# Layer 1 experts as three float32r products, with split weights in a ring of three

**Profiler page.** How to read it: one execution, slowest core, us unless ns; L and a number is a source line. 1 busy time by engine, 2 the same in 40 slices (tenths; PEclk the granted TensorE clock), 3 DMA queues, 4 the chain that set the end, 5 groups by cost and what they waited for, 6 DMA issues and landing times. The chain is left out here.

```text
span 1038.5 us, 15007 instructions
## 1 busy us (share of the span) xinstructions
PE 862.4 (83%) x4608; PEld 501.1 (48%) x4608; DVE 575.7 (55%) x1269; ACT 406.5 (39%) x686; POOL 312.1 (30%) x250
## 2 busy tenths in 40 slices
PE   4779999937998897999888856269999999999973
PEld 3665665611223344434434545136666656666642
DVE  7445788429787866777774333624434433443337
ACT  2134566614554567466557604002222222222210
POOL 2013666544000140151015013033433443333231
PEclk9899899965998999998998868579999999999985
DMA  9403355566221233443303304799633445433364
GB/s 272 119 21 122 105 184 196 177 174 173 63 83 42 82 108 105 159 118 112 133 21 113 112 21 151 205 253 286 160 93 89 102 106 115 87 87 93 72 170 144
DMA packets 158626, 130.53 MB, mean 126 GB/s; under 512 B 64145, under 2 KB 140193, under 8 KB 158561
## 3 DMA queue, kind: packets, MB, share of 16 engines
q1 hardware_dynamic: 151408, 110.15, 36.9%
q0 software_dynamic: 7152, 19.54, 6.7%
HBM read 83.63 MB, written 46.01 MB: 125 GB/s over the span
## 5 line engine op out<-in xcount | busy, mean ns | idle before, releaser
L1291 DVE TENSOR_REDUCE b_negmax<-b_psM 128x1 f32<-128x512 f32 x256 | 162.9, 682 | 59.4 <-PE b_psM L1453 56.7
L1222 ACT ACTIVATE b_probs<-b_psE 128x512 f32<-128x512 f32 x256 | 138.8, 595 | 118.1 <-PE b_psE L1471 117.3
L1453 PE MATMUL b_psM<-b_kst,b_qst 96*128 96x512 bf16 x256 | 98.8, 429 | 35.8 <-DVE b_negmax L1291 18.3
L1471 PE MATMUL b_psE<-b_qst,b_kst 98*128 98x512 bf16 x256 | 89.1, 408 | 16.5 <-ACT b_probs L1222 12.2
L1816 POOL DMA_INDIRECT scratch_ys<-d_y,d_put x39 | 40.3, 1034 | 130.6 <-ACT d_y L1853 127.9
L1989 PE MATMUL d_psG<-d_w,d_xT 128*128 x156 | 76.8, 615 | 3.0 <-issue 2.0
L1822 POOL TENSOR_TENSOR d_rs<-d_ss,d_neghalf 128x16 f32<-128x16 f32 x16 | 47.0, 2938 | 98.3 <-DVE d_ss L1918 98.3
L1480 PE MATMUL b_psV<-b_probs,b_vst 128*32 128x512 f32 x512 | 73.9, 651 | 2.5 <-ACT b_probs L1222 2.5
L1997 PE MATMUL d_psU<-d_w,d_xT 128*128 x156 | 75.5, 607 | 0.0
L2014 PE MATMUL d_psY<-d_w,d_hidden 128*128 x312 | 74.8, 382 | 0.0
L1471 PEld LDWEIGHTS b_psE<-b_qst,b_kst 98*128 98x128 bf16 x256 | 20.7, 99 | 106.9 <-ACT b_probs L1222 52.7
(11 more groups left out here) (353 smaller groups left out, 1657.8 us busy)
## 6 DMA issues: line engine op xcount, KB each, us to landing
scratch_parts<-a_parts SPq DMA_DIRECT2D x12, 512.0 KB, 4.2
b_qst<-scratch_parts SPq DMA_DIRECT2D x96, 64.0 KB, 2.3
b_kst<-scratch_parts SPq DMA_DIRECT2D x96, 64.0 KB, 2.3
scratch_parts<-b_part SPq DMA_DIRECT2D x24, 256.0 KB, 3.3
d_qst<-scratch_parts SPq DMA_DIRECT2D x96, 64.0 KB
d_kst<-scratch_parts SPq DMA_DIRECT2D x96, 64.0 KB
scratch_ys<-a_y SPq DMA_DIRECT2D x39, 128.0 KB, 1.7
scratch_v<-a_xn SPq DMA_DIRECT2D x4, 1024.0 KB, 6.7
```

What stands on the lines that cost most here:

```text
L1222: nc.scalar.activation(probs[k % PSLOTS][:, h, :], psE[h % 2][:, :], ACT.Exp, scale=float(HD) ** -0.5).then_inc(scores_used[h % 2], 1)
L1291: nc.vector.tensor_reduce(negmax[i][:, t, h:h + 1], psM[:, h % 2, :], AX_X, ALU.max, negate=True).then_inc(rows_used[h % 2], 1)
L1453: nc.tensor.matmul(psM[:, h % 2, :], qst[g][0:STACK, h, t * P:(t + 1) * P], kst[g][0:STACK, h, :], start=True, stop=True).then_inc(rows_re ...
L1471: nc.tensor.matmul(psE[h % 2][:, :], kst[g][0:STACKM, h, k * P:(k + 1) * P], qst[g][0:STACKM, h, :], start=True, stop=True).then_inc(score ...
```

**Old kernel.**

- median of 3 runs: 1037.55 us
- profiled execution, own time: 1040.41 us
- its span: 1038.5 us
- TensorE matmul busy: 862.4 us (83%)
- VectorE, ScalarE, GpSimd busy: 575.7, 406.5, 312.1 us
- DMA traffic: 130.53 MB, mean 126 GB/s
- mean granted TensorE clock: 0.902 of 2.4 GHz

**Computes.**

```python
xn = layernorm(x)
x = x + attention0(xn) + experts0(xn)      # softmax and linear memory attention; hidden 176
xn = layernorm(x)
x = x + lightning1(xn) + experts1(xn)      # chunked linear attention with decay; hidden 512
# experts1, for each expert e (w_gate, w_up: 256 x 512; w_down: 512 x 256):
g = silu(xn @ w_gate[e]) * (xn @ w_up[e])
out = out + combine[:, e:e + 1] * (g @ w_down[e])
```

**Patch.** Stage b loads layer 1's expert weights in pieces of 128 x 1024, two pieces ahead; ScalarE copies a piece to float32r (the high part), GpSimd subtracts that from the piece (the low part), SyncE stores both to scratch `w1`. This happens in 6 of the 16 slots of each batch. Stage d loads an expert's high and low parts into a ring of three slots, the next one when the last block of the slot's expert has been copied out, and computes each product as high x high + high x low + low x high. The activations are split likewise: ScalarE copies the transposed tile to float32r, VectorE subtracts. Lightning operands are stored in the layout in which they are read, so a chunk takes 4 loads and not 16; from chunk 2 on ScalarE's queue issues them. A chunk has 16 steps and not 12, and a block's `turn` comes ahead of its `down`. The results come back through two buffers and not four.

```diff
 STORES1 = 4
-PARTS1 = 3
+PARTS1 = 12
+RING = 3
+SPLITS = (1, 3, 6, 8, 11, 13)
+PIECE = 1024
...
         nc.vector.tensor_scalar(self.expert[:, :], self.whose[:, :], float(E - 1), None, ALU.min).then_inc(self.expert_done, 1)
+        if self.ring:
+            R = self.ring
+            nc.vector.tensor_scalar(self.leave[:, :], self.ends[:, :], 1.0, None, ALU.add).then_inc(self.expert_done, 1)
+            nc.vector.tensor_scalar(self.turns[:, :], self.whose[:, :], float(2 * R), None, ALU.is_ge).then_inc(self.turned, 1)
+            nc.vector.tensor_scalar(self.whose[:, :], self.whose[:, :], float(E - 1), None, ALU.min).then_inc(self.turned, 1)
+            dve.wait_ge(self.turned, 2)
+            nc.vector.scalar_tensor_tensor(self.turns[:, :], self.whose[:, :], float(R), self.turns[:, :], ALU.is_ge, ALU.add).then_inc(self.turned, 1)
+            dve.wait_ge(self.turned, 3)
+            nc.vector.scalar_tensor_tensor(self.slot[:, :], self.turns[:, :], float(-R), self.whose[:, :], ALU.mult, ALU.add).then_inc(self.expert_done, 1)
...
+            def load_piece(b, j):
+                src = io[("gate1", "up1", "down1")[j % 3]][2 * b + j // 3].rearrange("(k p) n -> p k n", p=P)
+                sp.dma_start(raw[j % 2][:, :].rearrange("p (k n) -> p k n", k=HT1 if j % 3 == 2 else KT), src).then_inc(raw_in[j % 2], 16)
...
+            for j in range(2):
+                load_piece(0, j)
...
+            def store_piece(b, j):
+                sp.wait_ge(raw_lo, len(SPLITS) * b + j + 1)
+                for i, tile in enumerate((rawhi, rawlo)):
+                    at = j % 3 * PIECE
+                    sp.dma_start(scratch["w1"][2 * b + j // 3, :, i, at:at + PIECE], tile[j % 2][:, :].bitcast(F32)).then_inc(raw_stored[j % 2], 16)
+            def pieces(b, slot, last):
+                j = piece(slot - 1)
+                if j is not None:
+                    store_piece(b, j)
+                    if not (last and j + 2 >= len(SPLITS)):
+                        load_piece(b, j + 2)
...
                     beside(k)
+                    pieces(b, TILES * g + k, last)
...
                 beside(TILES - 1)
+                pieces(b, TILES * g + TILES - 1, last)
+            def store_stack(n, op, j, order):
+                for i, part in enumerate(order):
+                    if part == j:
+                        for k in range(KT):
+                            sp.dma_start(scratch["stack1"][n, op, i * HD:(i + 1) * HD, k * HH:(k + 1) * HH, :].rearrange("d h t -> h d t"),
+                                         parts[j][:, k, :]).then_inc(part_stored, 16)
...
                 for j in range(3):
                     sp.wait_ge(part_done[j], 2 * n + 1)
-                    sp.dma_start(scratch["parts1"][n, j, 0:KT].rearrange("k p n -> p k n"),
-                                 parts[j][:, :, :]).then_inc(part_stored, 16)
+                    store_stack(n, 0, j, Q_PARTS)
...
-                sp.dma_start(scratch["sg"][n].rearrange("(t p) n -> p t n", p=P), sg[:, :, :]).then_inc(stored, 16)
+                sp.dma_start(scratch["rows1"][n, :, SG:SG + D].rearrange("(t p) n -> p t n", p=P), sg[:, :, :]).then_inc(stored, 16)
...
-                sp.dma_start(scratch["kd"][n].rearrange("(t p) n -> p t n", p=P), kd[:, :, :]).then_inc(stored, 16)
+                sp.dma_start(scratch["rows1"][n, :, KD:KD + D].rearrange("(t p) n -> p t n", p=P), kd[:, :, :]).then_inc(stored, 16)
...
+                    store_stack(n, 1, j, K_PARTS)
...
-                sp.dma_start(scratch["v1"][n].rearrange("(t p) n -> p t n", p=P),
+                sp.dma_start(scratch["rows1"][n, :, VV:ROWS1].rearrange("(t p) n -> p t n", p=P),
...
+            for stored_piece in raw_stored:
+                sp.wait_ge(stored_piece, 32 * BATCHES * len(SPLITS) // 2)
...
+            def split_piece(b, j):
+                p = len(SPLITS) * b + j
+                pool.wait_ge(raw_hi, p + 1)
+                if not (isinstance(p, int) and p < 2):
+                    pool.wait_ge(raw_stored[j % 2], 32 * (len(SPLITS) // 2 * b + j // 2))
+                nc.gpsimd.tensor_tensor(rawlo[j % 2][:, :], raw[j % 2][:, :], rawhi[j % 2][:, :].bitcast(F32), ALU.subtract).then_inc(raw_lo, 1)
...
                     beside(k)
+                    if piece(TILES * g + k) is not None:
+                        split_piece(b, piece(TILES * g + k))
...
+            def take_piece(b, j):
+                p = len(SPLITS) * b + j
+                act.wait_ge(raw_in[j % 2], 16 * (len(SPLITS) // 2 * b + j // 2) + 16)
+                if not (isinstance(p, int) and p < 2):
+                    act.wait_ge(raw_stored[j % 2], 32 * (len(SPLITS) // 2 * b + j // 2))
+                nc.scalar.activation(rawhi[j % 2][:, :], raw[j % 2][:, :], ACT.Copy).then_inc(raw_hi, 1)
...
                     beside(k)
+                    if piece(TILES * g + k) is not None:
+                        take_piece(b, piece(TILES * g + k))
...
-LSTEPS = 12
-NORMALISE, TURN, PROJECT = LSTEPS - 3, LSTEPS - 2, LSTEPS - 1
+LSTEPS = 16
+ROWS, STACKS, NORMALISE, TURN, PROJECT = 8, 10, 12, 13, 15
...
-        for kind, n in (("gate", b + 1), ("turn_h", b), ("up", b + 1), ("down", b), ("turn", b + 3)):
+        for kind, n in (("gate", b + 1), ("turn_h", b), ("up", b + 1), ("turn", b + 3), ("down", b)):
...
-        w = sb("w", [P, E, WCOLS])
+        w = sb("w", [P, RING, 2 * WCOLS], F32R)
...
-        xT = [sb(f"xT{i}", [P, KT, P]) for i in range(2)]
-        hidden = sb("hidden", [P, 4, H1])
-        h = [hidden[:, i, :] for i in range(2)]
-        hT = [hidden[:, 2 + i, :].rearrange("p (k n) -> p k n", n=P) for i in range(2)]
+        xT = [[sb(f"xT{i}{j}", [P, KT, P], F32R) for j in range(2)] for i in range(2)]
+        h = [sb(f"h{i}", [P, H1])[:, :] for i in range(2)]
+        hT = [[sb(f"hT{i}{j}", [P, HT1, P], F32R) for j in range(2)] for i in range(2)]
+        back = [sb(f"back{i}", [P, 2 * TILES * D]) for i in range(2)]
...
-        inrow = hidden[:, :, :].rearrange("p i n -> p (i n)").bitcast(BF16).rearrange("p (j n) -> p j n", n=P)
+        inrow = back[0][:, :].bitcast(BF16).rearrange("p (j n) -> p j n", n=P)
...
-        v = [sb(f"v{s}", [P, HEADS, VW]) for s in range(2)]
-        kd, sg, qd = ([sb(f"{n}{s}", [P, D]) for s in range(2)] for n in ("kd", "sg", "qd"))
+        rows = [sb(f"rows{s}", [P, ROWS1 - ROW0]) for s in range(2)]
+        v = [rows[s][:, VV - ROW0:ROWS1 - ROW0].rearrange("p (h w) -> p h w", w=VW) for s in range(2)]
+        kd, sg = ([rows[s][:, at - ROW0:at - ROW0 + D] for s in range(2)] for at in (KD, SG))
+        qd = [sb(f"qd{s}", [P, D]) for s in range(2)]
...
+        def load_rows(queue, n):
+            s, b, t = n % 2, n // NC, slice(n % NC * CH, (n % NC + 1) * CH)
+            if n >= 2:
+                queue.wait_ge(gated[s], n // 2)
+            queue.dma_start(rows[s][:, :], scratch["rows1"][b, t, ROW0:ROWS1]).then_inc(chunk_in[s], 16)
+            queue.dma_start(qd[s][:, :].rearrange("p (k n) -> p k n", k=KT),
+                            scratch["qd"][b, :, :, t].rearrange("k p n -> p k n")).then_inc(chunk_in[s], 16)
+        def load_stacks(queue, n, ops):
+            s, b, t = n % 2, n // NC, slice(n % NC * CH, (n % NC + 1) * CH)
+            if n >= 2:
+                queue.wait_ge(gated[s], n // 2)
+            for op in ops:
+                queue.dma_start((qst, kst)[op][s][:, :, :], scratch["stack1"][b, op, :, :, t]).then_inc(chunk_in[s], 16)
...
             def load_weights(e):
-                for name, at, k in (("gate1", GATE, KT), ("up1", UP, KT), ("down1", DOWN, HT1)):
-                    n = KT * H1
-                    sp.dma_start(w[:, e:e + 1, at:at + n].rearrange("p a (k n) -> p (a k) n", k=k),
-                                 io[name][e].rearrange("(k p) n -> p k n", p=P)).then_inc(w_in[e], 16)
+                for i in range(2):
+                    at = slice(i * WCOLS, (i + 1) * WCOLS)
+                    sp.dma_start(w[:, e % RING, at].bitcast(F32), scratch["w1"][e, :, i, :]).then_inc(w_in[e], 16)
...
-            load_chunk(0)
+            load_stacks(sp, 0, (0, 1))
+            load_rows(sp, 0)
...
             load_weights(0)
-            load_weights(1)
-            load_chunk(1)
-            for e in range(2, E, 2):
+            load_stacks(sp, 1, (0, 1))
+            load_rows(sp, 1)
+            for e in range(1, RING):
                 load_weights(e)
-                load_weights(e + 1)
-                weights_loaded(e - 2)
-                weights_loaded(e - 1)
-                load_chunk(e // 2 + 1)
-            weights_loaded(E - 2)
-            weights_loaded(E - 1)
-            for n in range(E // 2 + 1, CHUNKS):
-                load_chunk(n)
+            for e in range(RING):
+                weights_loaded(e)
+            sp.wait_ge(dispatch.expert_done, 3)
+            leave = [sp.value_load(dispatch.leave[0:1, e:e + 1], min_val=1, max_val=BLOCKS + 1) for e in range(E - RING)]
+            for e in range(RING, E):
```

(114 more changed lines are left out.)

2 lines of the change are left out of this document (removed).

**Estimate beforehand.** Stage d was taken to be bound by TensorE, its matmuls busy 299.38 of 310.00 us. Sum: -38 - 4 + 10 + 12 + 7 + 2 = -11 us, about 1026 us, range 1003 to 1048 us.

**After the run.** The kernel now needs 5.8% more time.

The changed kernel takes 1095.24 us (median of 10 runs, 1091.11 to 1104.36) beside 1036.53 us of the kernel before (median of 10 runs): a ratio of 1.0578, 95% interval 1.0534 to 1.0622, about 58 us slower.

What follows compares the result with a forecast made beforehand.

Steps and rivals of the forecast that it cites:

- the last stores ahead of the barrier: End of stage b: SyncE issues twelve stores of K's parts where three took 2.30 us, ahead of the barrier: 7 us.
- all new waits of stage d: Stage d: each turn needs ScalarE's copy, then VectorE's subtraction; ScalarE's in-order queue also issues chunk loads: 10 us allowed.
- The gain of the products: Stage d: cheaper float32r products save 0.98 us a block on TensorE, 38 us over 39 blocks.
- 4 us taken back: Stage d: longer distance between lightning steps takes back a few of TensorE's 10.6 us idle, 4 us in the sum.
- The rival: Stage d: hidden tile's two-engine split leaves TensorE waiting 0.9 us more per block, ending near 1051 us; slower overall: 0.27.
- the pieces, for which 12 us were predicted in stage b: Stage b: ScalarE gets 24 copies, GpSimd 24 subtractions; half of ScalarE's 24 us should show beside TensorE: 12 us.
- The fewer back buffers: End of the kernel: results returning through fewer buffers cost 2 us.

**Why the prediction was wrong.**

The prediction was 1026 us, faster; measured were 1095.24 us.

**The main cause: twelve stack stores per operand, priced once and only at the end.** Storing the lightning operands in the layout in which they are read raised SyncE's stores of Q's and K's parts from 6 to 24 per batch. The prediction took that for a matter of the last stores ahead of the barrier, and gave it 7 us. There it was about right: K's last stores took 8.46 us where they had taken 2.30. But with the old stores put back alone, stage b became 39.7 us shorter, so in stage b this part of the change costs about 40 us of the 58. (The kernel as a whole then took 1126.68 us, since ScalarE had twelve loads to issue per chunk; with SyncE issuing the chunk loads in both, the old stores made it 29.6 us faster.) It is paid in every batch: in the first two batches twelve stores keep SyncE for 9.7 to 9.8 us where three took 1.9 to 2.3 us, and two others wait for that. VectorE may not write K's first part before Q's parts are stored (25.6 us in four waits, where it was 6.9 us in two), and the next batch's maxima are sent behind K's stores, so that TensorE waits for them (10.0 us in three waits, where there were none). With tiles of K's own, on top of leaving the weight pieces out, VectorE's wait went and stage b became 19.6 us shorter, so the first of these makes about half; that the second makes the other half is read from the traces and was not tried. The failed step is the claim that the stores touch the path only at the end of the stage: 7 us were given for them, and 39.7 us measured.

The stores cost more than TensorE's idle time. In stage b TensorE executed the same matmuls before and after, but its busy time rose by 22 us and its granted clock fell, as the windows show (window, length, then busy times by engine, clock, DMA share, GB/s; before, then after):

```profile
245.00:652.00 407.00, 341.68 (x1748) 157.58 (x1748) 264.08 (x559) 221.34 (x334) 84.38 (x67) 0.90 0.30 95
```

```profile
245.00:702.40 457.40, 364.03 (x1747) 171.01 (x1747) 276.87 (x558) 242.54 (x357) 141.10 (x91) 0.83 0.56 180
```

The clock has two levels, 1.2 and 2.4 GHz; the mean granted share fell from 0.90 to 0.83. With the old stores put back alone TensorE was busy 345.63 us in stage b, at 0.88, and idle some 72 us: of the 39.7 us that the stores cost, 18.4 us are busy time and 21.3 us idle time. One wait shows how the two hang together. With tiles of K's own and no pieces, TensorE was granted the full clock from 515 to 525 us; it then idled 4.59 us until the maxima came, and from 531 to 541 us the mean granted share was 0.70, the same two score matmuls taking 1.04 us where they had taken 0.60; from 541 us on it had the full clock again. The Trainium skill ("TensorE: Matmul & The Clock Gate", section "HAM oscillation — how this bites in real kernels") says that waits between bursts of matmuls throttle the clock, so that the work after a wait is slow too. That wait agrees. The sum of idle time alone does not tell the clock, though: without the pieces stage b idled 95.8 us, more than the 93.4 us with them, at a share of 0.86 and with 349.3 us busy.

**ScalarE's issue of the chunk loads was named but not priced.** The prediction allowed 10 us for all new waits of stage d. ScalarE stood still 15.53 us over one load ahead of the first block, and TensorE waited 12.46 us for the copy behind it; over two other loads ScalarE stood 8.33 and 4.55 us. With the chunk loads moved to SyncE's queue and nothing else, the kernel took 1076.50 us, 18.7 us less; with twelve loads per chunk on ScalarE and the old stores, stage d was some 71 us longer than with two, by the medians. The Trainium skill ("DMA: Bandwidth & Descriptors", section "Issuing engines are not separate DMA queues") holds that issuing from several engines saves only the sequencer's time, "which is usually small relative to the DMA itself". From 978 to 986 us, with the DMA engines 79% busy, the trace agrees: 0.57 and 0.59 us of issue, beside a median of 6.3 us from issue to landing for K's stacks. The three long issues all fell where the DMA engines were 99 to 100% busy; there the issue was not small, ScalarE's own work stood behind it, and the measurement decides. Which engine issued made little difference to the longest of them: SyncE stood 14.00 us over the same load.

**The gain of the products was over-estimated, and more than half of it was lost to waits.** The prediction took 38 us, comparing whole lengths of records; the last record's end overlaps the next work, so starts are the better measure. TensorE's timeline with the chunk loads on SyncE, where each second row is the start of the next work:

```profile
860.08 0.39 PE L63 MATMUL d_psY<-d_w,d_hT 128*128 x1
...
861.62 0.62 PE L2120 MATMUL d_ps<-d_qst,d_kst 96*128 96x128 bf16 x8
862.05 0.48 PE L63 MATMUL d_psG<-d_w,d_xT 128*128 x1
...
863.53 0.40 PE L2120 MATMUL d_ps<-d_qst,d_kst 96*128 96x128 bf16 x4
```

A `down` takes 861.62 - 860.08 = 1.54 us and a `gate` 863.53 - 862.05 = 1.48 us. In the trace before, a `gate` starts at 844.82 us and a `down` at 859.55 us, and these are the rows behind them:

```profile
846.53 0.61 PE L2061 MATMUL d_ps<-d_state,d_qd 128*128 128x128 f32 x4
...
861.34 0.39 PE L2028 MATMUL d_ps<-d_qst,d_kst 96*128 96x128 bf16 x4
```

So they took 1.71 and 1.79 us. A block saves 2 x 0.23 + 0.25 = 0.71 us, 39 blocks 28 us, near the 31.6 us by which TensorE's busy time fell with the loads on SyncE. Of this the stretch of blocks kept 13.6 us: TensorE's idle time rose by 18 us, where the prediction had 10 us of new waits and 4 us taken back. Nearly all of it is in waits for VectorE's decayed scores and normalised rows and ahead of `turn`, which grew from 6.9 to 23.9 us. In the changed kernel itself, with the loads on ScalarE, the stretch kept nothing: TensorE was busy 23.3 us less and idle 29.4 us more. The rival, 0.9 us more wait in every block from the split of the hidden tile over two engines, did not come: TensorE waited 2.5 us in all for the tile's low part, and 1.7 us with the loads on SyncE.

**Right in size were** the pieces, for which 12 us were predicted in stage b: without them (unsplit weights in the place of both parts) it was 12.3 us shorter, and with the old stores put back it stayed 10.7 us longer than before. The reason given, that half of ScalarE's time for the copies shows, was not tried by itself. The fewer back buffers cost nothing: from the loading of the results to the end are 35.1 us before and 34.9 us after, where 2 us were predicted.

Sum: 39.7 us of stack stores and 10.7 us of pieces, which are stage b's 50.4 us by construction, and 18.7 us of issue on ScalarE, less 12.0 us that stage d gained against the kernel before once the loads were off ScalarE (386.4 to 374.4 us, of single executions), make 57.1 us; measured were 58.7 us.

**What to carry to other kernels.**

A layout that saves loads is paid for where it is written: count the transfers on the writing queue as well, and look for who waits on that queue and on the tiles that the stores read, in every pass of the loop and not only at its end. An engine that computes on the critical path should not issue transfers while the DMA engines are full: here that cost 18.7 us. A saving on the engine that bounds a stage need not come through whole: of 31.6 us less work on TensorE 13.6 us came off the stretch, since its waits for others grew by 18 us.

**What the runs showed of the hardware.**

- The time to issue a store was not set by its bytes here: twelve stack stores of 128 KB took SyncE 9.83 us (0.82 us each) and three part stores of 256 KB 1.97 to 2.30 us (0.66 to 0.77 us each), while in the same stage single stores of 512 KB (the weight pieces' halves) took 0.34 to 0.40 us at 405.88 to 414.28 us.
- The issue of one load of 384 KB on ScalarE took 0.57 and 0.59 us with the DMA engines 79% busy (978 to 986 us), and 15.53 us while SyncE's weight loads of 1536 KB each were in flight; DMA was 100% busy at 319 GB/s from 702.4 to 747.7 us. With SyncE issuing, the same load stood 14.00 us.
- Three float32r products in place of one float32 product of two passes took 1.48 us for 1.71 us on a `gate`: a float32r product of 512 columns started 0.23 us after the one before it, one of 256 columns 0.12 us. The granted clock was 1.00 in all of these rows.
- In the trace with tiles of K's own the granted clock was 1.00 from 515 to 525 us; after TensorE had idled 4.59 us, the mean granted clock was 0.70 from 531 to 541 us, and 1.00 again from 541 to 551 us.
